# A two-layer hybrid block: the maxima's rows sent from another queue, transfers split, and new orders of work

**Profile.** How to read it: one execution, slowest core, us unless ns; L and a number is a source line. 1 busy time by engine, 2 the same in 40 slices (tenths; PEclk the granted TensorE clock), 3 DMA queues, 4 the chain that set the end, 5 groups by cost and what they waited for, 6 DMA issues and landing times.

```text
span 831.9 us, 15025 instructions
## 1 busy us (share of the span) xinstructions
PE 742.1 (89%) x4320; PEld 563.3 (68%) x4320; DVE 565.5 (68%) x2769; ACT 492.6 (59%) x1086; POOL 566.9 (68%) x671
## 2 busy tenths in 40 slices
...
GB/s 314 127 103 129 64 104 74 158 82 112 124 83 127 56 153 111 145 128 87 123 59 172 101 115 119 92 118 57 169 56 108 114 79 119 74 120 65 28 46 26
DMA packets 47451, 88.25 MB, mean 106 GB/s; under 512 B 14980, under 2 KB 17796, under 8 KB 47368
## 3 DMA queue, kind: packets, MB, share of 16 engines
...
## 4 chain that ended last, share of the span: by engine, by line
PE 36%; DMA 19%; DVE 16%; SPq 9%; POOL 8%; ACT 7%; issue 5%; POOLq 0%; ACTq 0%; DVEq 0%
DVE SA L925 6%; DMA ND<-sums 6%; DMA sums<-Lc 5%; PE SB L416 4%; DMA QK<-mT 4%; PE SA L395 3%; DVE tw L982 3%; PE T L444 3%; PE T L432 3%; PE T L374 3%; PE T L445 3%; PE T L446 2%; PE T L376 2%; PE T L375 2%; SPq L279 2%
## 5 line engine op out<-in xcount | busy, mean ns | idle before, releaser
L925 DVE CUSTOM_DVE_ANT_0 SA<-SA,mask 128x128 f32<-128x128 f32 (+1 forms) x1024 | 334.1, 384 | 145.2 <-PE SA L399 118.4
L726 ACT ACTIVATE PT<-SB 128x512 f32<-128x512 f32 x384 | 221.1, 597 | 113.0 <-PE SB L416 108.5
L1081 POOL TENSOR_SCALAR_AFFINE_SELECT PT<-PT 128x512 f32<-128x512 f32 x256 | 159.2, 639 | 72.9 <-ACT PT L726 72.9
L416 PE MATMUL SB<-QK 100*128 100x512 f32 x384 | 157.0, 430 | 30.7 <-DMA QK<-mT 19.5
L925 DVE DVE_READ_ACCUMULATOR2_ANT nm<- 128x1 f32 x1024 | 141.5, 138 | 0.0
L374 PE MATMUL T<-XH,WQh 128*128 128x256 f32 x384 | 116.2, 303 | 10.6 <-DVE XL L891 8.7
L416 PEld LDWEIGHTS SB<-QK 100*128 100x128 f32 x384 | 72.5, 194 | 69.1 <-DMA QK<-mT 23.8
L395 PE MATMUL SA<-QK 96*128 96x512 f32 x256 | 109.9, 431 | 10.2 <-DVE nm L925 9.4
L375 PE MATMUL T<-XL,WQh 128*128 128x256 f32 x384 | 112.1, 292 | 0.0
L376 PE MATMUL T<-XH,WQl 128*128 128x256 f32 x384 | 112.0, 292 | 0.0
L432 PE MATMUL T<-PT,V 128*32 128x512 f32 x768 | 90.3, 604 | 1.6 <-POOL PT L1081 1.6
(11 more groups left out here) (100 smaller groups left out, 1610.3 us busy)
## 6 DMA issues: line engine op xcount, KB each, us to landing
...
```

The costliest lines, as they stand in the source:

```text
L416: e.matmul(SB[k % 2][:, :].rearrange("p (j q) -> p j q", j=4), keys(p, 100)[:, u % 2, i // 2, :], queries(p, 100)[:, :, min(i, 1), :], sta ...
L726: e.activation(PT[:, k % RING, :], SB[k % 2][:, :], ACT.Exp, scale=0.25).then_inc(S["ex"], 1)
L925: ins = e.tensor_tensor_reduce(x, x, mask[:, 256 - n:256], 1.0, LOWEST, ALU.add, ALU.max, nm[:, p % 2, 0, 8 * a + 2 * h + q:8 * a + 2 * h ...
L1081: e.affine_select(out=blk, in_=blk, compare_op=ALU.is_ge, fill=0.0, base=0, pattern=[[0, 4], [1, 128]], channel_multiplier=-1).then_inc(S[ ...
```

**Old kernel.**

- time, median of 3 runs: 836.05 us (833.83 to 841.2)
- the profiled execution: 833.72 us
- its span: 831.9 us, mean granted clock 0.957
- TensorE (PE) busy: 742.1 us, 89%
- VectorE (DVE) busy: 565.5 us, 68%
- ScalarE (ACT) busy: 492.6 us, 59%
- GpSimd (POOL) busy: 566.9 us, 68%
- TensorE busy from 300 to 400 us: 92.69 us
- TensorE busy from 800 to 832 us: 21.14 us

**Computes.**

```python
def attn(x, wq, wk, wv, wo):     # 32 query heads, 8 key heads, head size 16, rotary positions
    q, k, v = rope(x @ wq), rope(x @ wk), x @ wv
    p = softmax(causal(q @ k.T / 4))          # each key head serves 4 query heads
    return (p @ v) @ wo
def ffn(x):                      # 8 experts, the best 2 weighted, rank 16
    w = top2_softmax(x @ gate_w.T)
    return x @ base_w.T + base_b + 2 * sum_e(w[e] * (x @ lora_A[e].T) @ lora_B[e].T)
x = x + attn_a(layernorm(x)); x = x + ffn(layernorm(x))
x = x + attn_b(layernorm(x)); x = x + ffn(layernorm(x))
```

**Change tried.**

- `mr`, the two transfers of a pair's maxima, moves from the sync engine's list to ScalarE's, there behind its `mc`.
- `st(p)`, three transfers issued together, becomes `st(p, i)`, one transfer a call. The first of them waits for the high parts (`rh`) only.
- The softmax sums are gathered from every 16th row in place of every 32nd: Lc has 64 elements a partition, and the DRAM tensor has 8 rows of 1024.
- TensorE makes 5, 2 and 3 matmuls of a tile of ones (V, set by GpSimd) into a score buffer around the first transposes.
- The lists of all five engines are new, and so is the choice among the four buffers T.

The diff, with most of the lists left out:

```diff
@@ -238,46 +238,41 @@
                 e.dma_start(Qs[0:P:2, :, :], Qf[1:P:2, 0:5, :]).then_inc(S["sw"], 16)
                 e.dma_start(Qs[1:P:2, :, :], Qf[0:P:2, 0:5, :]).then_inc(S["sw"], 16)
 
-            def st(p):
+
+            def st(p, i):
                 s, gg = divmod(p, 4)
-                for b in range(3):
-                    w.wait_ge(S[f"rl{b}"], s + 1)
+                for b in ((0, 1), (2,), (0, 1, 2))[i]:
+                    w.wait_ge(S[f"rl{b}" if i else f"rh{b}"], s + 1)
                 w.wait_ge(S["b"], 6 * p - 18)
                 rows, done = slice(32 * gg, 32 * gg + 32), S[f"st{gg}"]
-                e.dma_start(QK[0:64, gg, 0:1024].bitcast(F32), Rh[rows, :, :].rearrange("r c t -> r (c t)").unsqueeze(
-                    1).to_broadcast([32, 2, 1024]).bitcast(F32)).then_inc(done, 16)
-                e.dma_start(QK[0:64, gg, 1024:1536].bitcast(F32),
-                            R[rows, 4:8, :].rearrange("r c t -> r (c t)").bitcast(F32)).then_inc(done, 16)
-                e.dma_start(QK[64:96, gg, :].bitcast(F32),
-                            R[rows, 0:6, :].rearrange("r c t -> r (c t)").bitcast(F32)).then_inc(done, 16)
-
-            def mr(p):
-                w.wait_ge(S["mc"], p + 1)
-                w.wait_ge(S["b"], 6 * p - 18)
-                e.dma_start(QK[96:98, p % 4, 0:1024].bitcast(F32),
-                            mT[:, p % 2, 0, :].bitcast(F32)).then_inc(S[f"md{p % 2}"], 16)
-                w.wait_ge(S["ml"], p + 1)
-                e.dma_start(QK[98:100, p % 4, 0:1024].bitcast(F32),
-                            mT[:, p % 2, 1, :].bitcast(F32)).then_inc(S[f"md{p % 2}"], 16)
+                if i == 0:
+                    e.dma_start(QK[0:64, gg, 0:1024].bitcast(F32), Rh[rows, :, :].rearrange("r c t -> r (c t)").unsqueeze(
+                        1).to_broadcast([32, 2, 1024]).bitcast(F32)).then_inc(done, 16)
+                elif i == 1:
+                    e.dma_start(QK[0:64, gg, 1024:1536].bitcast(F32),
+                                R[rows, 4:8, :].rearrange("r c t -> r (c t)").bitcast(F32)).then_inc(done, 16)
+                else:
+                    e.dma_start(QK[64:96, gg, :].bitcast(F32),
+                                R[rows, 0:6, :].rearrange("r c t -> r (c t)").bitcast(F32)).then_inc(done, 16)
 
             def xc(h):
                 w.wait_ge(S["oe0"], h + 1)
                 w.wait_ge(S["oe1"], h + 1)
                 w.wait_ge(S["rd"], 16 * h)
-                e.dma_start(Lc[:, :], EF[1:P:32, :, :, :, :].rearrange("p o q j t -> p (o q j t)")).then_inc(S["lc"], 16)
+                e.dma_start(Lc[:, :], EF[1:P:16, :, :, :, :].rearrange("p o q j t -> p (o q j t)")).then_inc(S["lc"], 16)
                 e.dma_start(ND[1:P:2, 0, :, :, :], EF[0:P:2, 1, :, :, :]).then_inc(S["xc"], 16)
 
             def rd(h):
                 w.wait_ge(S["rp"], h + 1)
                 w.wait_ge(S["rr"], 32 * h)
-                e.dma_start(sums.rearrange("a (b c) -> (a b) c", c=32), Lc[:, :]).then_inc(S["rd"], 16)
+                e.dma_start(sums.rearrange("a (b c) -> (a b) c", c=64), Lc[:, :]).then_inc(S["rd"], 16)
 
             def rr(h):
                 w.wait_ge(S["rd"], 16 * (h + 1))
                 w.wait_ge(S["mu"], h)
                 for o in range(2):
                     e.dma_start(ND[o:P:2, 1, :, :, :].rearrange("p q j t -> p (q j t)"), sums.rearrange(
-                        "(c o) x -> o c x", o=2)[o].unsqueeze(1).to_broadcast([4, 16, 512])).then_inc(S["rr"], 16)
+                        "r (o x) -> o r x", o=2)[o].unsqueeze(1).to_broadcast([8, 8, 512])).then_inc(S["rr"], 16)
...
-            sw(0); st(0); st(1); st(2); st(3); sw(1); mr(0); mr(1); mr(2); st(4); st(5); mr(3); xc(0); st(6)
-            rd(0); sw(2); mr(4); rr(0); st(7); mr(5); xc(1); mr(6); rd(1); rr(1); mr(7); st(8); st(9); xc(2)
-            st(10); rd(2); rr(2); mr(8); st(11); sw(3); mr(9); xc(3); mr(10); rd(3); store(0); rr(3); mr(11)
...
+            sw(0); st(0, 1); st(1, 1); st(0, 0); st(1, 0); st(0, 2); st(2, 0); st(3, 0); st(2, 1); st(1, 2)
+            st(2, 2); st(3, 2); st(3, 1); sw(1); st(4, 0); st(4, 1); st(5, 1); st(5, 0); st(4, 2); st(5, 2)
+            xc(0); st(6, 1); st(6, 0); rd(0); st(6, 2); sw(2); rr(0); st(7, 0); st(7, 2); st(7, 1); xc(1); rd(1)
...
@@ TensorE
+            def warm(n):
+                w.wait_ge(S["vinit"], 1)
+                for i in range(n):
+                    e.matmul(SB[1][:, 0:256], V[:, 0, 0, 0:4, :].rearrange("p g d -> p (g d)"),
+                             V[:, :, :, :, :].rearrange("p s o g d -> p (s o g d)")[:, 0:256], start=True, stop=True,
+                             skip_group_check=True)
...
                          skip_group_check=True).then_inc(S["fC"], 1)
 
-            front("a", 0, T[1], ("", -1)); front("a", 1, T[0], ("", -1)); qkv(0, 2, 0, T[2], ("", -1))
...
+            warm(5); front("a", 0, T[2], ("", -1)); warm(2); front("a", 1, T[0], ("", -1)); warm(3)
+            qkv(0, 2, 0, T[0], ("al", 1)); qkv(0, 0, 0, T[3], ("", -1)); qkv(0, 2, 1, T[0]); qkv(0, 2, 2, T[0])
+            qkv(0, 2, 3, T[0]); qkv(0, 0, 1, T[3]); qkv(0, 0, 2, T[3]); qkv(0, 1, 0, T[0], ("qe2", 0))
+            qkv(0, 1, 1, T[0]); qkv(0, 0, 3, T[3]); qkv(0, 1, 2, T[0]); qkv(0, 1, 3, T[0])
+            vT(0, T[3], ("qe0", 0)); front("a", 2, T[2], ("al", 0)); front("a", 3, T[0], ("qe1", 0))
+            front("a", 4, T[2], ("al", 2)); qkv(1, 2, 0, T[0], ("al", 3)); qkv(1, 2, 1, T[0])
+            qkv(1, 2, 2, T[0]); qkv(1, 2, 3, T[0]); qkv(1, 0, 0, T[3], ("ve", 0)); qkv(1, 0, 1, T[3])
+            qkv(1, 0, 2, T[3]); qkv(1, 0, 3, T[3]); qkv(1, 1, 0, T[0], ("qe2", 1)); qkv(1, 1, 1, T[0])
+            qkv(1, 1, 2, T[0]); qkv(1, 1, 3, T[0]); A(0, 0); A(0, 1); vT(1, T[3], ("qe0", 1))
+            front("a", 5, T[0], ("qe1", 1)); A(0, 2); A(0, 3); A(0, 4); A(0, 5); A(1, 0)
+            qkv(2, 2, 0, T[0], ("al", 5)); A(1, 1); M2(0, T[1], ("", -1)); qkv(2, 2, 1, T[0]); A(1, 2)
+            qkv(2, 2, 2, T[0]); A(1, 3); qkv(2, 2, 3, T[0]); A(1, 4); A(1, 5); qkv(2, 1, 0, T[0], ("qe2", 2))
+            B(0, 0); B(0, 1); qkv(2, 1, 1, T[0]); A(2, 0); A(2, 1); B(0, 2); M2(1, T[1], ("ml", 0))
+            qkv(2, 1, 2, T[0]); B(1, 0); A(2, 2); qkv(2, 1, 3, T[0]); B(1, 1); A(2, 3); B(1, 2); A(2, 4)
+            A(2, 5); A(3, 0); B(2, 0); B(2, 1); A(3, 1); M2(2, T[3], ("ve", 1)); B(2, 2); A(3, 2); B(3, 0)
...
@@ ScalarE
+            def mr(p):
+                w.wait_ge(S["mc"], p + 1)
+                w.wait_ge(S["b"], 6 * p - 18)
+                e.dma_start(QK[96:98, p % 4, 0:1024].bitcast(F32),
+                            mT[:, p % 2, 0, :].bitcast(F32)).then_inc(S[f"md{p % 2}"], 16)
+                w.wait_ge(S["ml"], p + 1)
+                e.dma_start(QK[98:100, p % 4, 0:1024].bitcast(F32),
+                            mT[:, p % 2, 1, :].bitcast(F32)).then_inc(S[f"md{p % 2}"], 16)
...
 
-            norm("a", 0); wh(0); norm("a", 1); wh(1); high("a", 0, T[1]); high("a", 1, T[0]); wh(2); wh(3)
-            krows(); wh(4); wh(5); wh(6); wh(7); qe(0, 2, T[2]); norm("a", 2); wh(8); wh(9); wh(10); wh(11)
...
+            norm("a", 0); wh(0); wh(1); norm("a", 1); wh(2); high("a", 0, T[2]); high("a", 1, T[0]); krows()
+            wh(3); wh(4); wh(5); wh(6); wh(7); norm("a", 2); wh(8); wh(9); wh(10); wh(11); wh(12)
+            qe(0, 2, T[0]); wh(13); wh(14); wh(15); wh(16); qe(0, 0, T[3]); qe(0, 1, T[0]); ve(0, T[3])
+            norm("a", 3); high("a", 2, T[2]); high("a", 3, T[0]); norm("a", 4); rh(0, 0); rh(0, 2); norm("a", 5)
+            rh(0, 1); qe(1, 2, T[0]); qe(1, 0, T[3]); qe(1, 1, T[0]); high("a", 4, T[2]); ve(1, T[3])
+            high("a", 5, T[0]); norm("a", 6); mc(0, T[1]); mr(0); qe(2, 2, T[0]); ex(0, 0); rh(1, 2); ex(0, 1)
+            rh(1, 0); mc(1, T[1]); ex(0, 2); ex(1, 0); mr(1); ex(1, 1); qe(2, 1, T[0]); ex(1, 2); rh(1, 1)
+            ex(2, 0); ex(2, 1); mc(2, T[3]); ex(2, 2); ex(3, 0); mr(2); ex(3, 1); ex(3, 2); ex(4, 0); ex(4, 1)
...
@@ -1257,7 +1283,7 @@
     args = [nc.dram_tensor("in_" + n, arrays[n].shape, mybir.dt.from_np(arrays[n].dtype),
                            kind="ExternalInput").ap() for n in _IN]
     out = nc.dram_tensor("out_0", (2048, 512), F32, kind="ExternalOutput").ap()
-    sums = nc.dram_tensor("sums", (8, 512), F32, kind="Internal").ap()
+    sums = nc.dram_tensor("sums", (8, 1024), F32, kind="Internal").ap()
     mid = nc.dram_tensor("mid", (2048, 512), F32, kind="Internal").ap()
     hybrid_block_kernel(nc, *args, sums, mid, out)
```

More of the change, by code:

```diff
@@ L342, in _ @@
[L342 to L346, removed]
@@ L347, in _ @@
-            rd(29); mr(62); rr(29); store(26); store(27); mr(63); xc(30); rd(30); rr(30); xc(31); rd(31); rr(31)
-            store(28); store(29); store(30); store(31)
+                st(4 * s + 4, 1); store(2 * s - 3); xl(s + 3)
+                if s == 8:
+                    wd(21)
+                st(4 * s + 5, 1); st(4 * s + 4, 0)
+                if s == 8:
+                    wd(22)
```

(138 more changed lines are left out.)

608 lines of the change are left out of this document (240 added, 368 removed).

**Estimate beforehand.** The prediction took TensorE, busy 742 of 832 us, to bound the kernel. From 836 us it took 14 for the maxima's rows, added 5 for ScalarE's issues, took 6 for the start and 1 for the tail: 820 us, range 806 to 838.

**Effect.** The changed kernel takes 799.89 us (798.41 to 804.08, 4 runs), the kernel before 837.9 us (4 runs beside it).

The account below looks back on a forecast made before the run.

Parts of the forecast that it names:

- TensorE bounds, so a gain must come from its idle 90 us or from stretches at a low clock: Whole kernel: TensorE is busy 742 of 832 us, other engines near two thirds, so only those two sources can give.
- The sums in eight rows change little: Softmax sums' trip through DRAM: the transfer's wait, not its bytes, ends the chain; no term in the sum.
- Minus 14 us for the maxima's rows on ScalarE's queue: TensorE's 19.5 us of waits: sent after ScalarE's copy, the rows no longer stand in the sync queue; 14 us off.
- Plus 5 us: ScalarE's issues hold each pair's exponentials back by 1.4 us and a wait for VectorE; some reaches TensorE, 5 us added.
- the 87 us: Issue time of 64 pairs' two maxima transfers, 0.70 and 0.66 us each, taking ScalarE from 493 to about 580 us.
- the feared 850 us: Strongest contrary case: a third of ScalarE's issue time reaches TensorE, 29 us not 5, and the start gives nothing.
- Minus 6 us at the start: Stretches at 25-35 and 50-60 us: earlier third-slot work and products of ones fill idle or low-clock time, 6 us off.
- minus 1 us at the tail: End of the kernel: 1 us taken off.
- The hole at 25 to 35 us: Start of the kernel: TensorE does 2.35 us of work there and its clock falls to 0.5; the new order should help.

**Why the prediction was wrong.**

The prediction was 820 us with a range of 806 to 838 us; the kernel takes 799.9 us. The direction was right, the cause was not: the gain was put down to another part of the change.

**The main cause.** The softmax sums go through DRAM and are read back in two reads in each of 32 half slots, each row broadcast to many partitions. Before, the read had four source rows outermost and ran at a DMA share of 0.25, four of 16 engines' worth, for 2.5 us. With eight rows the share reaches 0.45, and the reads take 1.5 to 2 us. (From the first issue to the last landing it is 5.5 us on average before, 3.9 us with eight rows.) This edit alone, in the kernel before, gave 803.2 us against 842.1 us, and the changed kernel without it took 836.0 us against 839.8 us. With eight rows gathered and written but only four read, the kernel before took 856.2 us, so it is the read. It can cost in two ways: GpSimd waits for the sums (69.4 us before, 32.7 us with this edit alone), and what is issued behind the read comes late. Only the second was shown by itself: an unused copy from four rows behind each eight-row read took the time from 803.2 to 876.1 us, with TensorE's waits for the maxima's rows and stacks at 60.2 us in place of 9.5. How the 39 us divide between the two wasn't measured. What can be read is where they show on TensorE: in the profiled executions, eight rows alone took 17.7 us off its idle time and 14.7 us off its busy time, for the same 4320 matmuls, with the mean granted clock at 0.974 in place of 0.957.

**TensorE bounds, so a gain must come from its idle 90 us or from stretches at a low clock.** Right. In the changed kernel its idle time fell to 55 us; its busy time stayed at 742 us, of which the ten products of ones are a part (735.0 us without them). With eight rows alone both of the named sources gave: 72.1 us idle, 727.4 us busy. The sum had no term for a clock regained by shorter waits; it took the low clock up only at the start.

**"The sums in eight rows change little, since the transfer's wait, not its bytes, ends the chain there."** This is the step that failed: a term put at about nothing that measured 39 us. The bytes read are the same, but not the number of DMA engines that carry them. The chain of the kernel before already had the read of the sums as its largest transfer, 6% of the span or 50 us, and GpSimd's 69.4 us of waits stood on the page. The share of 0.25 behind the last read was there to be found in the trace, had its stretches been asked for.

**Minus 14 us for the maxima's rows on ScalarE's queue, since they no longer stand behind other transfers in the sync queue.** Wrong cause. TensorE's 19.5 us of waits for them were real, but were put down to the order of the sync queue. Moved alone they made the kernel slower, 854.4 us against 842.1 us, with 26.5 us of waits: they were issued 0.6 us earlier on average, and landed 0.9 us later after their issue. With eight rows and no move they were issued no earlier, landed 0.6 us sooner, and the waits were 6.4 us. What they waited for is other transfers' load on the DMA engines, whichever queue they came from. The Trainium skill, "DMA: Bandwidth & Descriptors", in its rules for kernel authors, says that spreading transfers over several issuing engines saves only issue time because all run on the same 16 DMA engines. By that rule the move could not shorten the landing, and the traces agree: 4.3 us for a pair's two transfers from ScalarE's queue, 3.4 from the sync engine's.

**Plus 5 us, because ScalarE issues the transfers and its exponentials come late.** Not seen in the changed kernel: TensorE's wait for exponentials went from 10.9 to 8.1 us, and putting the transfers back in the sync queue gave 806.2 us, no gain. An issue took 0.62 us there, not the 0.70 and 0.66 us of the sync queue that the 87 us were made of. In the old orders the move did cost 12 us, close to the feared 850 us, though not by TensorE waiting for exponentials (9.1 us of waits).

**Minus 6 us at the start by the new order and the products of ones, minus 1 us at the tail.** Not there. The hole at 25 to 35 us stayed, TensorE ran 2.99 us of work in it (before 2.35 us) and its clock went to 1.2 GHz as before. Without the products of ones the kernel took 802.1 us. With every part of the change but the eight rows, the ratio to the kernel before was 1.000 (0.995 to 1.005), so the start, the tail and the new orders together brought no gain that can be measured. In their parts the orders do differ: the loop of eight slots is 11.6 us shorter than with eight rows alone in the old orders, and that is lost again before and behind it.
